# Two-layer attention CIN: diagonal weights written by small transfers, two field blocks added on GpSimd before the column sums

**Profiler page.** How to read it: one execution, slowest core, us unless ns; L and a number is a source line. 1 busy time by engine, 2 the same in 40 slices (tenths; PEclk the granted TensorE clock), 3 DMA queues, 4 the chain that set the end, 5 groups by cost and what they waited for, 6 DMA issues and landing times.

```text
span 2714.0 us, 87131 instructions
## 1 busy us (share of the span) xinstructions
PE 2575.2 (95%) x39316; PEld 1965.3 (72%) x39316; DVE 2008.2 (74%) x1714; ACT 1831.1 (67%) x2141; POOL 1913.1 (70%) x984
## 2 busy tenths in 40 slices
PE   0699999999999999999999999999999999999988
PEld 0577777777777777777777777777777777777765
DVE  0387887877777787877778777777877777787752
ACT  0377777677767777677777767777776776777652
POOL 7878778676778878766667878776676767767620
PEclk9899999999999999999999999999999999999998
DMA  1011233332333323323323333232322323223242
GB/s 36 21 53 58 64 87 91 91 94 81 90 91 88 96 87 86 97 85 91 89 83 94 88 95 88 84 97 86 93 87 82 93 81 101 87 82 107 86 132 97
DMA packets 136287, 231.77 MB, mean 85 GB/s; under 512 B 16635, under 2 KB 103483, under 8 KB 135916
## 3 DMA queue, kind: packets, MB, share of 16 engines
q1 hardware_dynamic: 130796, 223.56, 27.8%
q0 software_dynamic: 5120, 2.63, 0.7%
HBM read 213.02 MB, written 13.11 MB: 83 GB/s over the span
## 4 chain that ended last, share of the span: by engine, by line
PE 71%; DVE 9%; DMA 8%; ACT 6%; issue 3%; POOL 3%; ACTq 0%; POOLq 0%
PE wide L722 17%; PE bank_r L706 17%; PE bank_r L733 13%; PE bank_q L746 10%; PE wide L697 5%; DVE e L454 5%; DMA inv_bc<-inverse 4%; DMA inverse<-inv 4%; ACT e L558 4%; PE bank_z L783 3%; PE bank_q L754 2%; DVE inv L507 2%; ACT bank_i L565 2%; PE bank_q L763 2%; POOL rows L343 1%
## 5 line engine op out<-in xcount | busy, mean ns | idle before, releaser
L454 DVE TENSOR_TENSOR e<-e,bank_i 128x2000 f32<-128x2000 f32 x512 | 1145.6, 2237 | 496.7 <-ACT bank_i L565 496.1
L558 ACT ACTIVATE e<-wide 128x1600 f32<-128x1600 f32 x640 | 964.6, 1507 | 297.7 <-PE wide L722 294.0
L722 PE MATMUL wide<-xr,diag 32*128 32x200 f32 x10240 | 616.1, 354 | 35.6 <-ACT e L558 17.2
L706 PE MATMUL bank_r<-cw,x0t 128*128 128x200 f32 x3328 | 636.5, 343 | 3.3 <-ACT x0t L584 3.3
L706 PEld LDWEIGHTS bank_r<-cw,x0t 128*128 128x128 f32 x3328 | 558.1, 191 | 64.4 <-issue 60.3
L722 PEld LDWEIGHTS wide<-xr,diag 32*128 32x128 f32 x10240 | 421.3, 184 | 221.6 <-issue 113.4
L733 PE MATMUL bank_r<-e,consts 128*32 128x200 f32 x10240 | 511.3, 336 | 9.4 <-ACT res L606 8.9
L565 ACT COPY bank_i<-inv_bc 128x400 f32<-128x400 f32 x512 | 254.6, 497 | 327.8 <-DMA inv_bc<-inverse 182.2
L357 POOL TENSOR_TENSOR diag<-wd,consts 128x1280 f32<-128x1280 f32 x128 | 307.0, 2398 | 228.2 <-PE wide L722 227.5
L390 POOL TENSOR_TENSOR x_pad<-x_pad,ways 128x1600 f32<-128x1600 f32 x128 | 462.1, 3611 | 1.5 <-DVE x_pad L515 1.5
L746 PE MATMUL bank_q<-e,vsel 128*32 128x200 f32 x8192 | 447.5, 336 | 2.3 <-ACT stage L616 2.3
(11 more groups left out here) (77 smaller groups left out, 1766.5 us busy)
## 6 DMA issues: line engine op xcount, KB each, us to landing
inv_bc<-inverse SPq DMA_DIRECT2D x512, 200.0 KB, 3.2
cw<-in_cw SPq DMA_DIRECT2D x303, 312.5 KB
inverse<-inv SPq DMA_DIRECT2D x128, 100.0 KB
rows<-in_tbl,ids_sb POOLq DMA_INDIRECT x160, 2.6
e<-in_cw SPq DMA_DIRECT2D x6, 312.5 KB
x_pad<-in_cw SPq DMA_DIRECT2D x4, 312.5 KB
cw<-in_cw SPq DMA_DIRECT2D x1, 1200.0 KB
cw<-in_w SPq DMA_DIRECT2D x1, 800.0 KB
```

The source lines that it names most:

```text
L454: dve.tensor_tensor(part, part, inv_ps.unsqueeze(1).to_broadcast([P, NI, 2 * G1]), ALU.mult).then_inc(norm1_ready, 1)
L558: act.activation(e1[n % 2][:, :, i, :], wide[:, :, 0:2 * G1], ACT.Exp).then_inc(exp1_ready, 1)
L706: last = pe.matmul(res_ps, x0t[:, c, :], cw0[:, c, :], start=c == 0, stop=c == TCHUNKS - 1)
L722: last = pe.matmul(wide[:, b, h * G1:(h + 1) * G1], diag[at_b, h, i, :, :].rearrange("p k f -> p (k f)"), xr[n % 2][at_b, h, :], start=Tru ...
```

**Starting point.**

| | before |
|---|---|
| time, median of 3 runs | 2720.65 us (2718.91 to 2721.22) |
| profiled execution: its own time | 2715.79 us |
| profiled execution: span of the trace | 2714.0 us |
| TensorE matmuls busy | 2575.2 us (95%) |
| TensorE weight loads busy | 1965.3 us (72%) |
| VectorE busy | 2008.2 us (74%) |
| ScalarE busy | 1831.1 us (67%) |
| GpSimd busy | 1913.1 us (70%) |
| mean granted TensorE clock | 0.992 |
| hardware DMA queue | 130796 packets, 223.56 MB, 27.8% of 16 engines |

**Reference program.**

```python
def _cin(inputs, params):
    res = inputs
    outs = []
    for wq, wk, wv, cw in params:
        x0_wk = inputs * wk
        x0_wv = inputs * wv
        xi_wq = res * wq
        phi = jnp.einsum('bfk,bgk->bkfg', x0_wk, xi_wq)
        alpha = jax.nn.softmax(phi, axis=2)
        x = alpha * jnp.transpose(x0_wv, (0, 2, 1))[:, :, :, None]
        x = x.reshape(Bb, Kk, -1)
        out = jnp.einsum('bkc,cj->bjk', x, cw[0])
        outs.append(out)
        res = out
    cat = jnp.concatenate(outs, axis=1)
    return cat.sum(axis=-1)
...
z = _cin(e, ...)
h = jnp.concatenate([z, dense_ctx], axis=1)
h = jnp.maximum(h @ W_top1 + b_top1, 0.0)
h = jnp.maximum(h @ W_top2 + b_top2, 0.0)
y = h @ W_top3
```

**Patch.**

- The diagonal is no longer made by a multiply on GpSimd. Two diagonal buffers are zeroed once by VectorE, and for each tile SyncE issues sixteen transfers from `wd` to the diagonal, each for 8 partitions. The layout of `wd` and of the diagonal changes so that each partition's part is 320 contiguous bytes; the weights of `args1` are then read with a step of 10 elements (40 bytes).
- GpSimd adds the exponentials of groups 0 and 1 into `e1_two`. TensorE sums four groups in place of five: `e1_two`, 2, 3 and 4. None of the sums runs before `args1(n, 3)` now, and the first layer's `res0` is cut into 6, 5 and 2 chunks in place of 6 and 7.
- To make room, `xr` has one buffer, the ring of first-layer results `res` has five places and not nine (its sum `z0_sum` runs every four tiles), and `best0_neg` shares memory with `z_acc`. The copy of `res` on ScalarE comes after `exp1(n, 2)`.

```diff
-RING = 9
+RING = 5
...
-        xr = [sb(f"xr{i}", [P, 2, G1]) for i in range(2)]
-        diag = sb("diag", [P, 2, NI, KH, FB])
+        xr = sb("xr", [P, 2, G1])
+        diag = [sb(f"diag{i}", [P, KH * FB, 2 * NI]) for i in range(2)]
...
+        e1_two = sb("e1_two", [P, GROUPS, 2 * G1])
...
+            def spread_diag(m):
+                sp.wait_ge(wd_ready, 2 * (m // OCT + 1))
+                need(sp, args1_done, NI * (m - 1))
+                for k in range(KH):
+                    sp.dma_start(diag[m % 2][k::KH, k * FB:(k + 1) * FB, :],
+                                 wd[m // OCT % 2][k::KH, m % OCT, :, :, :].rearrange("p f h i -> p f (h i)")).then_inc(diag_in[m % 2], 16)
...
+            sp.wait_ge(diag_cleared, 2)
+            spread_diag(0)
+            spread_diag(1)
             for n in range(1, TILES + 1):
                 spread_inverse(n - 1)
+                if tile(n + 1):
+                    spread_diag(n + 1)
...
-            def spread_diag(m):
-                pool.wait_ge(wd_ready, m // OCT + 1)
-                need(pool, args1_done, NI * m)
-                pool.tensor_tensor(
-                    diag[:, :, :, :, :].rearrange("p h i k f -> p (h i) k f"),
...
-                    spread_diag(0)
                     weigh0(n + 3)
                     below0_times_r(n + 4)
                 else:
                     below0_times_r(n + 4)
+                    if tile(n):
+                        pool.wait_ge(exp1_ready, NI * n + 2)
+                        need(pool, two_summed, n)
+                        pool.tensor_tensor(e1_two[:, :, :], e1[n % 2][:, :, 0, :], e1[n % 2][:, :, 1, :], ALU.add).then_inc(two_ready, 1)
                     weigh0(n + 3)
...
-                if tile(n + 1) and n >= 0:
-                    spread_diag(n + 1)
...
             def args1(n, i):
                 if i == 0:
                     pe.wait_ge(xr_ready, n + 1)
-                    pe.wait_ge(diag_ready, n + 1)
+                    pe.wait_ge(diag_in[n % 2], 16 * KH * (n // 2 + 1))
...
-                                         diag[at_b, h, i, :, :].rearrange("p k f -> p (k f)"),
-                                         xr[n % 2][at_b, h, :], start=True, stop=True)
+                                         diag[n % 2][at_b, :, h * NI + i],
+                                         xr[at_b, h, :], start=True, stop=True)
...
             def sums(m, i):
-                pe.wait_ge(exp1_ready, NI * m + i + 1)
-                if i == 0:
+                if i == 1:
+                    pe.wait_ge(two_ready, m + 1)
+                else:
+                    pe.wait_ge(exp1_ready, NI * m + i + 1)
+                if i == 2:
                     pe.wait_ge(res_copied, min(m + 3, TILES))
                 for h in range(2):
                     for b in range(GROUPS):
-                        last = pe.matmul(sum_ps[b * K:(b + 1) * K, :], sel_w[:, h, :],
-                                         e1[m % 2][:, b, i, h * G1:(h + 1) * G1],
-                                         start=i == 0 and h == 0, stop=i == NI - 1 and h == 1)
+                        part = e1_two[:, b, :] if i == 1 else e1[m % 2][:, b, i, :]
+                        last = pe.matmul(sum_ps[b * K:(b + 1) * K, :], sel_w[:, h, :], part[:, h * G1:(h + 1) * G1],
+                                         start=i == 2 and h == 0, stop=i == NI - 1 and h == 1)
+                if i == 1:
+                    last.then_inc(two_summed, 1)
...
                 if tile(n + 2):
-                    res0(n + 2, 0, TCHUNKS // 2)
+                    res0(n + 2, 0, 6)
                 if here:
                     args1(n, 1)
                 if tile(n + 2):
-                    res0(n + 2, TCHUNKS // 2, TCHUNKS)
+                    res0(n + 2, 6, 11)
                 if done:
                     turn_pooled(n - 2)
                 if here:
                     args1(n, 2)
-                    sums(n, 0)
+                if tile(n + 2):
+                    res0(n + 2, 11, TCHUNKS)
...
                     args1(n, 3)
-                    sums(n, 1)
+                    sums(n, 2)
...
                 if here:
-                    sums(n, 2)
                     sums(n, 3)
+                    sums(n, 1)
                     sums(n, 4)
```

More of the change, by code:

```diff
@@ L37 @@
 A, R, V = range(3)
-IDENT, SEL, MASK_K, MASK_F, SIGN, SELZ, FOLD, CONSTS = 0, 128, 192, 208, 216, 220, 280, 312
+IDENT, SEL, MASK_F, SIGN, SELZ, FOLD, CONSTS = 0, 128, 192, 200, 204, 264, 296
 def tile(n):
@@ L79, in z0_tiles, with z0_half @@
     return [(m, m - (OCT * k - OCT // 2)) for m in range(OCT * k - OCT // 2, OCT * k + OCT // 2) if tile(m)]
+def z0_half(n):
+    q, r = divmod(n + 2, GROUPS)
+    return q if r == 0 and 1 <= q <= TILES // GROUPS else None
 def build(nc, dram, out):
@@ L90, in build @@
     ACT = mybir.ActivationFunctionType
-    X = mybir.AxisListType.X
+    X, XY = mybir.AxisListType.X, mybir.AxisListType.XY
     with ExitStack() as ctx:
@@ L105, in build @@
         sel_w = consts[:, SEL:SEL + 2 * K].rearrange("p (h m) -> p h m", h=2)
-        mask_k = consts[:, MASK_K:MASK_K + KH]
         mask_f = consts[:, MASK_F:MASK_F + FB]
@@ L111, in build @@
         field_w = sb("field_w", [P, 3, F])
-        field_d = sb("field_d", [P, 2, F])
+        field_d = sb("field_d", [P, 2 * F])
         field_t = sb("field_t", [P, 2 * NI])
@@ L123, in build @@
         best0 = [sb(f"best0_{i}", [P, OCT, F]) for i in range(2)]
-        best0_neg = sb("best0_neg", [P, OCT, F])
         ends = sb("ends", [P, 2, OCT])
-        wd = [sb(f"wd{i}", [P, OCT, 2, F]) for i in range(2)]
+        wd = [sb(f"wd{i}", [P, OCT, FB, 2, NI]) for i in range(2)]
         top_d = sb("top_d", [P, OCT, 2])
@@ L143, in build @@
         z_acc = sb("z_acc", [P, 2, G1])
+        best0_neg = z_acc[:, :, :].rearrange("p r g -> p (r g)")[:, 0:OCT * F].rearrange("p (t f) -> p t f", f=F)
         zt = sb("zt", [HG + DENSE, 4, B])
@@ L147, in build @@
         w3 = sb("w3", [P, H2 // P])
-        warm = sb("warm", [P, 1])
         spare = e1[0][:, :, :, :].rearrange("p b i g -> p (b i g)")
@@ L165, in build @@
         late_homes = [piece_of(vt[:, :, :].rearrange("p i q -> p (i q)"), 0),
-                      piece_of(diag[:, :, :, :, :].rearrange("p h i k f -> p (h i k f)"), 0)]
-        spare_homes = [piece_of(spare[:, 6 * B:], j) for j in range(6)]
+                      piece_of(diag[0][:, :, :].rearrange("p q i -> p (q i)"), 0),
+                      piece_of(diag[1][:, :, :].rearrange("p q i -> p (q i)"), 0)]
+        spare_homes = [piece_of(spare[:, 6 * B:], j) for j in range(5)]
         last_homes = early_homes + first_layer_homes + late_homes + spare_homes
@@ L222, in build @@
         xr_ready = sem("xr_ready")
-        diag_ready = sem("diag_ready")
+        diag_cleared = sem("diag_cleared")
+        diag_in = [sem(f"diag_in{i}") for i in range(2)]
         args1_done = sem("args1_done")
         exp1_ready = sem("exp1_ready")
+        two_ready = sem("two_ready")
+        two_summed = sem("two_summed")
         sum1_done = sem("sum1_done")
@@ L265, in _ @@
                 sp.dma_start(field_w[at_g, :, :], dram["field_w"]).then_inc(loads_in, 16)
-                sp.dma_start(field_d[at_g, :, :], dram["field_d"]).then_inc(loads_in, 16)
+                sp.dma_start(field_d[at_g, :], dram["field_d"]).then_inc(loads_in, 16)
                 sp.dma_start(wq1[at_g, :], dram["wq1"]).then_inc(loads_in, 16)
@@ L352, in _ @@
                                mask_f.unsqueeze(1).to_broadcast([P, 2 * NI, FB]), ALU.mult).then_inc(mask_w_ready, 1)
-            def spread_diag(m):
-                pool.wait_ge(wd_ready, m // OCT + 1)
-                need(pool, args1_done, NI * m)
-                pool.tensor_tensor(
-                    diag[:, :, :, :, :].rearrange("p h i k f -> p (h i) k f"),
-                    wd[m // OCT % 2][:, m % OCT, :, :].rearrange("p h (i f) -> p (h i) f", f=FB).unsqueeze(2).to_broadcast([P, 2 * NI, KH, FB]),
-                    mask_k.unsqueeze(1).unsqueeze(3).to_broadcast([P, 2 * NI, KH, FB]), ALU.mult).then_inc(diag_ready, 1)
             def spread_v(m):
@@ L415, in step @@
                         pool.wait_ge(signed, 1)
-                    w = wd[o % 2][:, :, :, :].rearrange("p t h f -> p t (h f)")
-                    pool.tensor_tensor(w, w, field_d[:, :, :].rearrange("p h f -> p (h f)").unsqueeze(1).to_broadcast([P, OCT, 2 * F]),
+                    w = wd[o % 2][:, :, :, :, :].rearrange("p t f h i -> p t (f h i)")
+                    pool.tensor_tensor(w, w, field_d[:, :].unsqueeze(1).to_broadcast([P, OCT, 2 * F]),
                                        ALU.mult).then_inc(wd_scaled, 1)
@@ L421, in step @@
                     pool.wait_ge(wd_top, o + 1)
-                    w = wd[o % 2][:, :, :, :].rearrange("p t h f -> p (t h) f")
-                    pool.tensor_tensor(w, w, top_d[:, :, :].rearrange("p t h -> p (t h)").unsqueeze(2).to_broadcast([P, 2 * OCT, F]),
```

(53 more changed lines are left out.)

**Outcome.** Change in run time: +4.0%.

The changed kernel takes 2829.36 us, the median of 4 executions (2828.2 to 2831.0), against 2719.78 us for the kernel before beside it: a ratio of 1.0405, 95% interval 1.0392 to 1.0418. It is slower by 110 us, where the forecast was about 2670 us, and it lies outside the forecast range of 2610 to 2800.

What follows compares the result with a forecast made beforehand. The prediction took TensorE to set the pace, with VectorE close behind: 2721 us, less 88 for fewer sums, plus 38 for the strided weight read, about 2670 us, range 2610 to 2800.

Steps and rivals of the forecast that it cites:

- the strided read: TensorE's weight loads for the arguments, 40 bytes between elements: slowed but mostly under the matmuls, 0.3 us a tile, 38 us.
- The rival of 2843 us: TensorE's argument groups: loads double to 1.31 us and set group length, 224 us less 102 saved; slower overall had 0.35.
- the 102 us that busy time gave: TensorE's sum matmuls: eight of forty go, saving 0.80 us a tile, 102 us over 128 tiles.
- The VectorE limit of 88 us: VectorE's wait for the column sums: 0.69 us of slack a tile lets at most 88 us of the saving through.
- The transfers were called hidden: SyncE's queue: sixteen transfers a tile at 0.42 us each, 6.7 us of 20, one tile ahead of use, cost nothing.
- The prediction's weaker rival: SyncE's queue: cw1 fetches behind the transfers meet the reciprocals' round trip and lengthen VectorE's cycle; no size or own chance.
- GpSimd fitted, as forecast: GpSimd: the diagonal's 2.40 us a tile goes, an add of 1600 elements, 3.0 us, fits where the waits were.

**Why the prediction was wrong.**

The change is slower because TensorE's weights for the arguments are read with 40 bytes between elements. One load takes 312 ns where it took 184, a group of arguments (16 matmul instructions) 1.25 us where it took 0.96, and five groups in each of 128 tiles add 186 us to TensorE's busy time. TensorE is the bottleneck, so nearly all of it reaches the end: the same read put into the kernel before, where GpSimd still made the diagonal, cost 173 us (2890.9 us, one execution, against 2717.8). In a run that gave each group of arguments another step, a load took 185 and 191 ns at 4 and 8 bytes, and 320, 325 and 313 ns at 16, 32 and 40 bytes.

The forecast of 2670 us took 88 us for what the fewer sums save and 38 us for what the strided read costs.

- **The step that failed, and the main one: the strided read.** The prediction saw the read, and saw that a strided copy of ScalarE takes twice the time per element, but it took only 0.3 us a tile for it, 38 us, because the loads "stay mostly under the matmuls". They do not. The read added 1.45 us a tile to TensorE's busy time, five times as much, and 173 us to the time. In both kernels a group lasts as long as its loads and 0.25 to 0.30 us more (0.66 of 0.96 us before, 1.00 of 1.25 after), so what the loads gain in length the group gains almost in full. No row of the trace before supported the discount.
- **The rival of 2843 us had the right mechanism, and its number was partly luck.** It let the loads double and set the length of the group. Its read of 224 us was too dear by 50 to 57 us (the loads grew to 1.00 us a group and not to 1.31), its saving of 102 us was too large by 25 to 33, and it had no term for the transfers, 14 us. These errors nearly cancel, and it ended 14 us from the measured 2829.
- **The sums on TensorE were worth less than the 102 us that busy time gave.** With five groups summed again the changed kernel took 77 us more (2906.7, one execution). Part of the difference to 102 is that the busy time of a group holds its end, which overlaps the start of the next: in one step of the changed kernel three groups of 0.86 us start 0.67 us apart, and 0.67 us a tile would be 86.
- **The VectorE limit of 88 us was not what held the time.** The prediction cut the 102 us to 88, the time that VectorE waited for the sums. With the contiguous read and without the transfers the kernel took 2649.0 us, 70 us under the kernel before. VectorE still waited 54 us for the sums in that run, so 70 is not a limit that VectorE set. The 70 is close to the 77 us that eight matmuls less are worth; the first layer's matmuls, cut into three pieces, rose in busy time from 636.5 to 670.3 us, and how much of that shows in the end was not measured apart. VectorE's own work also fell by 32 us (2008.2 to 1975.9), which the prediction did not count and no run takes apart.
- **The transfers were called hidden: right here, wrong next to a quicker TensorE.** The prediction took 0.42 us for each of the sixteen transfers a tile, the length of a load at the start; the instruction took 0.557 us, and 0.61 us passed from one to the next, so sixteen take almost 10 of 21 us. In the changed kernel they cost 14 us (2815.7 without them). With the weights read contiguously they and the order that they force on the `cw1` fetches cost 79 us (2728.4 against 2649.0): SyncE waits 345 us and not 267 for the landing of the reciprocals' write, ScalarE waits for the reciprocals with the next exponential behind, and TensorE waits for ScalarE (85 us and not 27). The prediction's weaker rival had said that the fetches, issued behind the transfers, would meet this round trip. Whether the fetches or the transfers slow it stays open, since the run that took the transfers away took away the late place of the fetches too.
- **GpSimd fitted, as forecast, though its add was sized too small.** It takes 3.61 us where 3.0 was estimated by the rate of the diagonal's multiply. The trace before had a nearer row: a multiply of the same 1600 elements in which neither operand stands still, at 3.61 us. GpSimd still waits 4.5 us a tile for the pooling (580.3 us in all).

From run to run: the kernel before 2718; the whole change but with contiguous weights and without the transfers 2649 (-69); the strided read put back 2816 (+167); the transfers put back 2829 (+14). These are differences between runs, so they add up in any case, and the size of a part depends on the order: put back ahead of the strided read, the transfers cost 79 us. The two runs with contiguous weights (2649 and 2728) read other values than the diagonal's, and the two without the transfers (2649 and 2816) keep the diagonals of the first two tiles; no run here is a correct kernel at 2649.

On the read, the Trainium skill, in "SBUF — State Buffer", under "Door 1: The DMA port swizzle (why `[64,N]` ≈ `[32,N]`)", says that SBUF has 16-byte lines, that at least two accesses to a line are needed to hide the memory's latency, and that each move to another line costs. By that rule steps of 1 and 2 fp32 elements are quick and 4, 8 and 10 slow, and the trace agrees: 185 and 191 ns against 320, 325 and 313. The same paragraph gives "4 fp32" as the step that is still free; the measured 320 ns at a step of 4 differs, and the measurement decides.

**What to carry to other kernels.**

A layout that is convenient for the writer of a buffer is paid by its reader: where the reader is the bottleneck engine and reads it every tile, keep the weights of a matmul contiguous, or at most 8 bytes apart (191 ns a load against 185 here, and 312 at 40 bytes). What a writer would pay for the scattered side was not tried with transfers here; in the kernel before, GpSimd wrote the contiguous layout even a little faster (2.40 us against 2.57). A cost that a trace shows on another engine is better taken in full into the sum than discounted by "it is hidden", unless a row shows slack for it. And before small transfers are called free on an idle queue, look at what then comes later in that queue's order: here it was the fetches and, behind them, the reciprocals' round trip, a chain that the strided read hid (14 us) and that showed once the read was contiguous (79 us).

**What the runs showed of the hardware.**

- A weight load of 32 x 128 fp32 takes 185 to 191 ns at steps of 4 and 8 bytes and 313 to 325 ns at steps of 16, 32 and 40 bytes: some 130 ns more, about 1 ns a column, with no growth from 16 to 40 bytes. At 40 bytes a group of 16 such matmul instructions takes 1.25 us and not 0.96.
- Issuing one transfer of 8 partitions x 320 bytes within SBUF takes SyncE's queue 0.61 us from one to the next. The instruction itself takes 0.557 us, more than the 0.42 us of a load of 32 partitions at the start of the kernel before (its `field_d`), and more than the 0.289 us of a 312.5 KB fetch of `cw1` there. So in these rows the size does not set the cost.
- GpSimd adds two fp32 operands of 1600 elements, both read element by element, in 3.61 us, 2.26 ns an element, and multiplies two such operands in the same time. Where one operand stands still along the innermost axis it took 2.88 us for 1600 elements (1.80 ns an element), and 2.40 us for the diagonal's 1280 (1.87 ns).
